# First stage of an attention and FFN layer: normalization by two token tiles shared by GpSimd and ScalarE, transposes copied by ScalarE, and eight of the second head pair's projection pieces made there

## The chip, the cores and the metric

The kernel runs on all 8 cores of one Trainium2 chip, with the same program on each core and different data. No core talks to another. The metric is device microseconds of the slowest core. TensorE (PE) multiplies matrices, VectorE (DVE), ScalarE (ACT) and GpSimd (POOL) work on elements, and SyncE (SP) issues the DMAs. PSUM is the memory that TensorE writes, in 8 banks of 128 x 512 float32.

## The reference

The input is 4 sequences of 4096 tokens with 1024 features. One layer is computed:

```python
def rmsnorm(x, w):
    var = jnp.mean(jnp.square(x), axis=-1, keepdims=True)
    return x * jax.lax.rsqrt(var + eps) * w
# attention, 16 heads of 64
x = rmsnorm(tokens, norm_w)
q = x @ Wq
k, v = jnp.split(x @ Wkv, 2, axis=-1)
sim = jnp.einsum('bhid,bhjd->bhij', q, k) * SCALE      # causal mask, softmax
out = jnp.einsum('bhij,bhjd->bhid', attn, v)
out = jax.nn.sigmoid(x @ Wg) * out                     # one gate for each head
return out @ Wout
# FFN, hidden 3072, int weights times 1/127
h = jax.nn.silu(gate) * up
# layer
x = x + _layernorm(attn_ref(_layernorm(x), ...))
x = x + _layernorm(ffn_ref(_layernorm(x), ...))
```

## The kernel before, in words

Two cores share a sequence. Each holds all 4096 tokens of it as 32 token tiles of 128, of which it owns 16 (every second one) for the queries, the output and the FFN.

**First stage.** The 32 tiles are worked on in 8 superblocks of four. SP loads a tile into one of 8 slots of `xt` (128 x 1024 float32). DVE takes its statistics: two BN_STATS of 512 columns for each tile, and one BN_AGGR. The layer norm and the RMS norm together become one scale `rs` and one shift `nmr` for each token. ACT takes the square root, DVE the reciprocal and the shift (L794, L796), and ACT writes all four normalized tiles `xn` in bf16 (L716, 4 slots). TensorE transposes a tile with 8 matmuls against an identity into a PSUM bank (L486, banks 0 to 3). DVE copies tiles 0 and 2 of a superblock from there into `xatt` (L822), ACT tiles 1 and 3 (L722).

From `xatt` come the projections of the first of the eight head pairs (called groups, g = 0 to 7). They are made in pieces of 512 columns: eight for k, eight for v, four for q (the own tiles only). A k or q piece is 8 matmuls of 512 columns (L516), a v piece 32 matmuls of 128 columns (L506). DVE casts a finished piece out of its bank into `kt`, `qt` or `vg` (L805, L807, L811). A short product (L525) gives the gates. Each engine runs its own list in order. TensorE's is: transposes of superblock s, then the pieces of superblock s - 1. DVE's is: statistics of superblock s, copies of superblock s - 1, casts of superblock s - 2. The four lists are coupled by semaphores alone:

```python
for s in range(NSB + 2):          # DVE, before
    if s < NSB:
        chain = superblock_stats(s, chain)
    ... # copies of s - 1, then casts of s - 2
```

GpSimd in this stage only multiplies weights by `norm_w` (L413, three units of 128 x 1024 for each group, L417 for the gates) and casts `Wout` (L424).

**Attention stages.** One stage for each group, of 36 batches of two score tiles. In a batch TensorE makes the scores of the next batch (L560, banks 0 to 5), then the projection units of the next group that fall to the batch (half a piece each, bank 7), then the weighted sum of the batch before (L591, bank 6). ACT takes the exponentials (L738), DVE masks and normalizes. `pieces_of` spreads the 40 units of the next group's 20 pieces evenly over the 36 batches. In the last group the output projection takes the units' place (L601).

**Rest.** GpSimd adds the residual and normalizes again for the FFN: `row_scales` (L433, L434, L437), L446, L450 and L460. The FFN runs in four chunks of 512 tokens (L676, L695). The change does not touch it.

The names that the change and the prediction touch are `superblock_stats` and the loop after `evacuate` on DVE, `project` and the loop after `gate_tiles` on TensorE, the first loop of `act_program`, the loop over WUNITS in `pool_program`, and `pieces_of`.

## Time and profile before

| what | value |
|---|---|
| median of 3 runs | 1302.34 us (1300.57 to 1374.74) |
| the profiled execution | 1301.05 us, slowest core's span 1299.5 us |
| spans of the 8 cores | 1289.9 to 1299.5 us |
| PE busy | 1209.3 us, 93% of the span |
| ACT busy | 685.5 us, 53% |
| DVE busy | 470.2 us, 36% |
| POOL busy | 239.4 us, 18% |

A share is that of the whole span and hides the stages. In the page's row of 40 slices (32.5 us each) PE's first four digits are 2788 and nearly all later ones 9, so what room TensorE has lies in the first stage. The granted clock is given there in tenths of full speed.

### The profile page before, as it was taken

What the parts mean: (1) busy time and instruction counts of PE and PEld (TensorE: products, weight loads), DVE (VectorE), ACT (ScalarE), POOL (GpSimd) and SP (SyncE); (2) the same over time, 40 slices, a digit from 0 to 9 for tenths busy, and PEclk for the clock granted to TensorE, in tenths of its full rate; (3) what the DMA queues carried; (4) which work ended last, traced back from release to release, by engine and by line L of the source; (5) the groups of instructions that cost most, each with busy time, mean ns of one, the idle gap of its engine ahead of it and who ended that gap; (6) DMA issues with size and microseconds to landing.
All of it is one profiled execution on the core that took longest, in us unless ns stands there. A gap on an engine that the chain in (4) does not pass through costs nothing.

```text
span 1299.5 us, 31096 instructions; the slowest of 8 cores (1289.9 to 1299.5 us)
## 1 busy us (share of the span) xinstructions
PE 1209.3 (93%) x12544; PEld 711.0 (55%) x12544; DVE 470.2 (36%) x949; ACT 685.5 (53%) x777; POOL 239.4 (18%) x256
## 2 busy tenths in 40 slices
PE   2788999999999999999969899999899989998997
PEld 1554675867668576776835544444344434443443
DVE  5874343243333324333336546412221222122212
ACT  4666888988888888888846621111211121112111
POOL 2022212222221213210025687200000000000000
PEclk9998999999999999999979999999999999999999
DMA  8763445535444454520032238521442144214401
GB/s 265 226 210 118 139 143 157 199 112 173 133 154 152 134 180 136 191 101 8 8 105 70 70 123 264 206 92 65 146 154 89 65 146 154 90 65 146 153 26 65
DMA packets 70668, 170.02 MB, mean 131 GB/s; under 512 B 24192, under 2 KB 24448, under 8 KB 70528
## 3 DMA queue, kind: packets, MB, share of 16 engines
q1 hardware_dynamic: 70528, 168.04, 40.3%
q8 instruction: 102, 1.67, 0.5%
q14 instruction: 38, 0.31, 0.1%
HBM read 136.55 MB, written 27.26 MB: 126 GB/s over the span
## 4 chain that ended last, share of the span: by engine, by line
PE 86%; DVE 7%; issue 3%; DMA 2%; ACT 1%; SPq 0%; DVEq 0%; ACTq 0%
PE ps L676 26%; PE ps L516 13%; PE ps L695 13%; PE ps L591 10%; PE ps L560 10%; PE ps L506 9%; PE ps L601 4%; DVE bst_sb L782 2%; DMA xt<-x 1%; DVE bsr L877 1%; DMA oall<-on 1%; DVE rg L865 1%; DVE x L885 1%; PE ps L611 0%; DVE on L869 0%
## 5 line engine op out<-in xcount | busy, mean ns | idle before, releaser
L738 ACT ACTIVATE pt<-ps 128x1024 bf16<-128x1024 f32 x576 | 528.9, 974 | 124.7 <-PE ps L560 113.6
L676 PE MATMUL ps<-x2t,gu 128*128 128x512 bf16 x1536 | 341.6, 384 | 12.2 <-DVE hT L963 11.8
L676 PEld LDWEIGHTS ps<-x2t,gu 128*128 128x128 bf16 x1536 | 151.2, 99 | 196.2 <-issue 22.7
L591 PEld LDWEIGHTS ps<-vg,pt 128*128 128x128 bf16 x4352 | 168.4, 98 | 64.0 <-issue 33.1
L516 PE MATMUL ps<-xatt,wsl 128*128 128x512 bf16 x768 | 196.8, 386 | 6.5 <-DVE kt L805 5.4
L759 ACT ACTIVATE sil<-ps 128x512 bf16<-128x512 f32 x96 | 57.0, 597 | 266.8 <-PE ps L676 266.7
L591 PE MATMUL ps<-vg,pt 128*128 128x65 bf16 x4352 | 185.4, 193 | 12.5 <-DVE on L869 10.1
L560 PE MATMUL ps<-qt,kt 64*128 64x256 bf16 (+1 forms) x2304 | 170.4, 267 | 2.7 <-ACT gates_sb L726 1.9
L695 PE MATMUL ps<-wd,hT 128*128 128x512 bf16 x768 | 166.4, 379 | 0.0
L963 DVE TENSOR_TENSOR hT<-sil,ps 128x512 bf16<-128x512 bf16 x96 | 65.8, 688 | 264.8 <-ACT sil L759 264.8
L506 PE MATMUL ps<-wsl,xatt 128*128 128x128 bf16 x2048 | 133.8, 219 | 0.3 <-DVE vg L811 0.2
L506 PEld LDWEIGHTS ps<-wsl,xatt 128*128 128x128 bf16 x2048 | 115.4, 98 | 22.4 <-issue 18.0
L695 PEld LDWEIGHTS ps<-wd,hT 128*128 128x128 bf16 x768 | 75.1, 98 | 90.6
L429 POOL CAST wbf<-stage 128x1024 bf16<-128x1024 int32 x72 | 75.4, 1048 | 247.2 <-DMA gub<-wbf 138.2
L516 PEld LDWEIGHTS ps<-xatt,wsl 128*128 128x128 bf16 x768 | 63.8, 99 | 91.5 <-issue 37.1
L560 PEld LDWEIGHTS ps<-qt,kt 64*128 64x128 bf16 x2304 | 88.8, 94 | 27.4 <-issue 2.8
L811 DVE CAST vg<-ps 128x512 bf16<-128x512 f32 x64 | 44.3, 693 | 122.0 <-PE ps L506 121.8
L805 DVE CAST kt<-ps 128x512 bf16<-128x512 f32 x64 | 44.2, 690 | 93.6 <-PE ps L516 93.6
L413 POOL TENSOR_TENSOR wsl<-stage,normw_sb 128x1024 bf16<-128x1024 f32 x24 | 45.3, 1896 | 175.0 <-DMA stage<-wqkv 175.0
L601 PE MATMUL ps<-wout_sb,oall 128*128 128x512 bf16 x256 | 61.9, 387 | 12.8 <-DMA oall<-on 9.5
L852 DVE TENSOR_TENSOR pt<-pt,masks_sb 128x512 bf16<-128x512 bf16 x128 | 59.2, 495 | 19.3 <-ACT pt L738 17.7
L486 PE MATMUL ps<-identb_sb,xn 128*128 128x128 bf16 x256 | 22.9, 253 | 33.5 <-ACT xn L716 32.6
(54 smaller groups left out, 555.3 us busy)
## 6 DMA issues: line engine op xcount, KB each, us to landing
gu<-gub SPq DMA_DIRECT2D x96, 512.0 KB, 3.6
xt<-x SPq DMA_DIRECT2D x32, 512.0 KB, 6.5
stage<-wqkv SPq DMA_DIRECT2D x24, 512.0 KB, 4.7
stage<-wgate SPq DMA_DIRECT2D x24, 512.0 KB, 5.5
stage<-wup SPq DMA_DIRECT2D x24, 512.0 KB, 5.8
gub<-wbf SPq DMA_DIRECT2D x48, 256.0 KB, 4.9
stage<-wdown SPq DMA_DIRECT2D x24, 512.0 KB, 5.5
rowbuf<-x SPq DMA_DIRECT2D x16, 512.0 KB, 4.2
```

What stands on the lines that cost most here:

```text
L429: p.tensor_copy(wbf[:, f % 2, :], stage_i[:, u % 3, :]).then_inc(w_cv, 1)
L506: i = t.matmul(bank[:, q * 128:(q + 1) * 128], xatt[:, dc, tok:tok + 128], wsl[:, g % 2, 2, dc, :], start=(dc == 0), stop=(dc == DC - 1))
L516: i = t.matmul(bank, w, rhs, start=(dc == 0), stop=(dc == DC - 1))
L560: m = t.matmul(ps[:, 2 * (tile % 3) + h, kk * nq:kk * nq + nq], kt[pr, g % 2, kb * 128:(kb + 1) * 128], qt[pr, g % 2, q0:q0 + nq], start=T ...
L591: m = t.matmul(o_block()[:, s, h, :], pt[:, tile % 6, c0:c0 + 128], vg[:, g % 2, kb, 65 * h:65 * h + 65], start=(kb == 0 and s == 0 and h ...
L601: m = t.matmul(ps[:, bank, :], oall[:, c, i * 128:(i + 1) * 128], wout[:, c, h * 512:(h + 1) * 512], start=(c == 0), stop=(c == DC - 1))
L676: m = t.matmul(ps[:, 2 * (n % 2) + w, :], gu[:, n % 4, w, dc, :], x2t[:, c, dc, :], start=(dc == 0), stop=(dc == DC - 1))
L695: m = t.matmul(ps[:, 4 + 2 * (i % 2) + half, :], hT[:, hc, k * 128:(k + 1) * 128], wd[:, hc, half * 512:(half + 1) * 512], start=(hc == 0) ...
L738: a.activation(out=dst, in_=src, func=AF.Exp, scale=0.125)._wait_ge(qk_ok, tile + 1).then_inc(exp_ok, 1)
L759: a.activation(out=sil[:, n % 2, :], in_=ps[:, 2 * (n % 2), :], func=AF.Silu, scale=DEQ).then_inc(silu_ok, 1)
L852: v.tensor_tensor(p2, p2, m, ALU.mult)._wait_ge(exp_ok, tile + 1).then_inc(mask_ok, 1)
L963: v.tensor_tensor(hT[:, hc, :], sil[:, n % 2, :], ps[:, 2 * (n % 2) + 1, :], ALU.mult).then_inc(h_ok, 1)
```

## The change

It rewrites the first stage, and moves 8 of the second group's 20 pieces into it.

- Statistics are taken and passed on by two tiles. GpSimd computes scale and shift (four small operations, one of them a power of -1/2) and normalizes the even tile of the two. ACT normalizes the odd one. The square root on ACT is gone.
- ACT copies all four transposed tiles, DVE none.
- The first three weight units are multiplied by DVE, the later ones by GpSimd between its tiles.
- Pieces of the first stage use three banks (5, 6, 7), so a piece waits for the cast of the third before it.
- k0 to k5, q0 and q1 of group 1 are made in the first stage. Its remaining 12 pieces (24 units) are spread over the 36 batches of group 0.
- SP's order of loads changes: constants later, the second group's weights between token tiles.

```diff
-PIECES_FIRST = []
-for _s in range(NSB):
-    PIECES_FIRST += [("k", _s), ("v", _s)]
-    if _s % 2:
-        PIECES_FIRST.append(("q", _s // 2))
+
+EARLY = {2: ["k0"], 3: ["k1"], 4: ["q0", "k2"], 5: ["k3"], 6: ["k4", "q1"], 7: ["k5"]}
 PIECES_NEXT = ([("k", p) for p in range(NSB)] + [("q", p) for p in range(4)]
                + [("v", p) for p in range(NSB)])
...
+PHASE1 = []
+for _s in range(NSB):
+    _own = [(0, "k", _s), (0, "v", _s)] + ([(0, "q", _s // 2)] if _s % 2 else [])
+    PHASE1.append((_own, [(1, e[0], int(e[1])) for e in EARLY.get(_s, ())]))
+PORDER = [q for _own, _early in PHASE1 for q in _own + _early]
+NP1 = len(PORDER)
+FILL = {}
...
+    FILL[_g] = [(_g, k, p) for k, p in PIECES_NEXT if (_g, k, p) not in PORDER[:NP1]]
+    PORDER += FILL[_g]
+PINDEX = {q: n for n, q in enumerate(PORDER)}
+
+
+def pieces_done(g, kinds):
+
+    return max(n for q, n in PINDEX.items() if q[0] == g and q[1] in kinds) + 1
...
+NDVE_UNITS = 3
+UNIT_BY_TILES = {3: 3, 5: 4, 6: 5, 8: 6}
+
+UNIT_BY_LOAD = {3: (0, 1, 2), 6: (3,), 9: (4,), 11: (5,), 13: (6,)}
...
+    todo = 2 * len(FILL[g + 1])
+    u0, u1 = (-(-todo * k // BATCHES_PER_GROUP) for k in (b, b + 1))
+    return [(FILL[g + 1][u // 2], u % 2) for u in range(u0, u1)]
...
-        def piece_bank(g, n):
-            return 5 if g == 0 and n % 2 else 7
+        def piece_bank(n):
+            return 5 + n % 3 if n < NP1 else 7
...
+            for t in range(NTILE):
                 if t >= 8:
-                    sp.wait_ge(xn_ok, t - 7)
+                    wait_normalized(sp, t - 8)
                 sp.dma_start(out=xt[:, t % 8, :], in_=x_tile(t)).then_inc(x_ld[t % 8], 16)
-                if t == 7:
-                    load_unit(3)
...
+                if t == 1:
+                    sp.dma_start(out=identb[:], in_=identb_in).then_inc(ident_in, 16)
+                elif t == 3:
+                    sp.dma_start(out=normw[:], in_=normw_in).then_inc(normw_ld, 16)
+                elif t == 7:
+                    sp.dma_start(out=masks[:], in_=masks_in).then_inc(masks_ld, 16)
+                for u in UNIT_BY_LOAD.get(t, ()):
+                    load_unit(u)
...
+            p.wait_ge(normw_ld, 16)
+            chain = 0
+            for n in range(NTILE // 2):
+                p.wait_ge(stats_ok, n + 1)
+                p.tensor_scalar(ve[:, n, :], mv[:, n, :, 1], 1.0 + EPS_R, EPS_R * EPS_L,
+                                ALU.mult, ALU.add)
+                p.tensor_scalar(nm[:, n, :], mv[:, n, :, 0], -1.0, None,
+                                ALU.mult).then_inc(pool_chain, 1)
+                p.wait_ge(pool_chain, chain + 1)
+                p.tensor_tensor(rs[:, n, :], ve[:, n, :], minus_half[:],
+                                ALU.pow).then_inc(pool_chain, 1)
+                p.wait_ge(pool_chain, chain + 2)
+                p.tensor_tensor(nmr[:, n, :], nm[:, n, :], rs[:, n, :],
+                                ALU.mult).then_inc(rs_ok, 1)
+                chain += 2
+                tile = 2 * n
+                if tile >= 4:
+                    p.wait_ge(tp_ok, tile - 3)
+                p.tensor_scalar(xn[:, tile % 4, :], xt[:, tile % 8, :], nm[:, n, 0:1],
+                                rs[:, n, 0:1], ALU.add, ALU.mult).then_inc(xn_even, 1)
+                if n in UNIT_BY_TILES:
+                    convert(UNIT_BY_TILES[n])
+            for u in range(NFIRST_UNITS, len(WUNITS)):
+                convert(u)
...
-                    if n == 0:
-                        t.wait_ge(w_cv, WINDEX[("w", g, 2)] + 1)
-                    if g == 0:
-                        if n >= 2:
-                            t.wait_ge(proj_ev, seq - 1)
-                    else:
-                        t.wait_ge(proj_ev, seq)
+                    if kind == "k" and p == 0:
+                        wait_converted(t, WINDEX[("w", g, 2)])
+                    if n >= NP1:
+                        t.wait_ge(proj_ev, n)
+                    elif n >= 3:
+                        t.wait_ge(proj_ev, n - 2)
...
             for s in range(NSB + 1):
                 if s < NSB:
                     for k in range(4):
                         transposes(4 * s + k)
                 if s >= 1:
-                    t.wait_ge(xatt_even, 2 * s)
-                    t.wait_ge(xatt_odd, 2 * s)
-                    for n, (kind, p) in enumerate(PIECES_FIRST):
-                        if (p if kind != "q" else 2 * p + 1) == s - 1:
-                            project(0, n, 0)
-                            project(0, n, 1)
-                    gate_tiles(s - 1)
+                    t.wait_ge(xatt_ok, 4 * s)
+                    own, early = PHASE1[s - 1]
+                    for piece in own:
+                        project(piece, 0)
+                        project(piece, 1)
+                    if s >= 2:
+                        gate_tiles(s - 2)
+                    if s == NSB:
+                        gate_tiles(s - 1)
+                    for piece in early:
+                        project(piece, 0)
+                        project(piece, 1)
 
             def scores(b):
                 g, nb = divmod(b, BATCHES_PER_GROUP)
                 if nb == 0:
-                    t.wait_ge(proj_ev, NPIECE * g + (NKQ if g else NPIECE))
+                    t.wait_ge(proj_ev, pieces_done(g, "kq"))
                 if b == 0:
                     t.wait_ge(gate_exp, 1)
+                elif b == 1:
+                    t.wait_ge(proj_ev, NP1)
...
             for s in range(NSB):
-                sl = s % 2
-                a.wait_ge(stats_ok, s + 1)
-                if s >= 2:
-                    a.wait_ge(rs_ok, s - 1)
-                a.activation(out=sd[:, sl, :], in_=mv[:, sl, :, 1], func=AF.Sqrt,
-                             scale=1.0 + EPS_R, bias=eps[:, 0:1]).then_inc(sd_ok, 1)
-                a.wait_ge(rs_ok, s + 1)
-                for k in range(4):
-                    t = 4 * s + k
-                    if t >= 4:
-                        a.wait_ge(tp_ok, t - 3)
-                    a.activation(out=xn[:, t % 4, :], in_=xt[:, t % 8, :], func=AF.Identity,
-                                 scale=rs[:, sl, k:k + 1],
-                                 bias=nmr[:, sl, k:k + 1]).then_inc(xn_ok, 1)
...
+                for tile in (4 * s + 1, 4 * s + 3):
+                    n = tile // 2
+                    a.wait_ge(rs_ok, n + 1)
+                    if tile >= 4:
+                        a.wait_ge(tp_ok, tile - 3)
+                    a.activation(out=xn[:, tile % 4, :], in_=xt[:, tile % 8, :],
+                                 func=AF.Identity, scale=rs[:, n, 1:2],
+                                 bias=nmr[:, n, 1:2]).then_inc(xn_odd, 1)
+                for tile in range(4 * s, 4 * s + 4):
+                    a.wait_ge(tp_ok, tile + 1)
+                    a.copy(xatt[:, :, tile * 128:(tile + 1) * 128],
+                           tp_bank(tile).rearrange("p (d c) -> p d c", d=DC)
+                           ).then_inc(xatt_ok, 1)
 
...
-            def superblock_stats(s, chain):
...
+            def two_tile_stats(n, chain):
+                for k in range(2):
+                    tile = 2 * n + k
+                    v.wait_ge(x_ld[tile % 8], 16 * (tile // 8 + 1))
                     for hf in range(2):
-                        i = v.bn_stats(bst[:, 2 * k + hf, :],
-                                       xt[:, t % 8, hf * 512:(hf + 1) * 512])
+                        i = v.bn_stats(bst[:, 4 * (n % 2) + 2 * k + hf, :],
+                                       xt[:, tile % 8, hf * 512:(hf + 1) * 512])
                 i.then_inc(dve_chain, 1)
                 v.wait_ge(dve_chain, chain + 1)
...
+                for k in range(2):
+                    b0 = 4 * (n % 2) + 2 * k
+                    i = v.bn_aggr(mv[:, n, k, :], bst[:, b0:b0 + 2, :])
                 i.then_inc(stats_ok, 1)
...
-                v.reciprocal(rs[:, sl, :], sd[:, sl, :]).then_inc(dve_chain, 1)
-                v.wait_ge(dve_chain, chain + 2)
-                v.scalar_tensor_tensor(nmr[:, sl, :], mv[:, sl, :, 0], -1.0, rs[:, sl, :],
-                                       ALU.mult, ALU.mult).then_inc(rs_ok, 1)
-                return chain + 2
-
-            def evacuate(g, n):
-                kind, p = (PIECES_FIRST if g == 0 else PIECES_NEXT)[n]
-                bank = ps[:, piece_bank(g, n), :]
-                v.wait_ge(proj_ok, NPIECE * g + n + 1)
+                return chain + 1
+
...
             for s in range(NSB + 2):
+                pieces = sum(PHASE1[s - 2], []) if s >= 2 else []
                 if s < NSB:
-                    chain = superblock_stats(s, chain)
-                if 1 <= s <= NSB:
-                    for k in (0, 2):
-                        t = 4 * (s - 1) + k
-                        v.wait_ge(tp_ok, t + 1)
-                        v.tensor_copy(xatt[:, :, t * 128:(t + 1) * 128],
-                                      tp_bank(t).rearrange("p (d c) -> p d c", d=DC)
-                                      ).then_inc(xatt_even, 1)
-                if s >= 2:
-                    for n, (kind, p) in enumerate(PIECES_FIRST):
-                        if (p if kind != "q" else 2 * p + 1) == s - 2:
-                            evacuate(0, n)
+                    chain = two_tile_stats(2 * s, chain)
+                for piece in pieces[0:2]:
+                    evacuate(piece)
+                if s < NSB:
+                    chain = two_tile_stats(2 * s + 1, chain)
+                if s == 0:
+                    v.wait_ge(normw_ld, 16)
+                    for u in range(NDVE_UNITS):
+                        v.wait_ge(w_ld[u % 3], 16)
+                        scale_unit(v, WUNITS[u], stage[:, u % 3, :]).then_inc(w0_cv, 1)
+                for piece in pieces[2:]:
+                    evacuate(piece)
```

DVE's list in the first stage, before the change. A superblock here reads statistics of four tiles, scale and shift, two copies, then casts; `bst_sb` holds the partial statistics, `kt`, `vg` and `qt` the finished pieces:

```order
L782 BN_STATS bst_sb<-xt 128x6 x8
L789 BN_AGGR mv_sb<-bst_sb 128x2 x4
L794 RECIPROCAL rs_sb<-sd_sb 128x4
L796 SCALAR_TENSOR_TENSOR nmr_sb<-mv_sb,rs_sb 128x4
L822 COPY xatt<-ps 128x8x128 x2
L805 CAST kt<-ps 128x512
L811 CAST vg<-ps 128x8x64
L807 CAST qt<-ps 128x512
```

And with the change, the same place (superblock 5, whose casts are those of superblock 3 and of one early piece):

```order
L829 BN_STATS bst_sb<-xt 128x6 x4
L835 BN_AGGR mv_sb<-bst_sb 128x2 x2
L845 CAST kt<-ps 128x512
L851 CAST vg<-ps 128x8x64
L829 BN_STATS bst_sb<-xt 128x6 x4
L835 BN_AGGR mv_sb<-bst_sb 128x2 x2
L847 CAST qt<-ps 128x512
L845 CAST kt<-ps 128x512
```

The copies and the small operations have left DVE. The casts of k and v now stand between the two halves of the statistics, where they stood behind all of them.

TensorE's list from the transposes of the last superblock to the first scores, before the change (`identb_sb` marks transposes, `wgh_sb` gates, `qt,kt` scores):

```order
L486 MATMUL ps<-identb_sb,xn 128x128 x32
L516 MATMUL ps<-xatt,wsl 128x512 x8
L506 MATMUL ps<-wsl,xatt 128x128 x32
L525 MATMUL ps<-wgh_sb,xatt 128x16 x16
L516 MATMUL ps<-xatt,wsl 128x512 x8
L506 MATMUL ps<-wsl,xatt 128x128 x32
L516 MATMUL ps<-xatt,wsl 128x512 x8
L525 MATMUL ps<-wgh_sb,xatt 128x16 x16
L560 MATMUL ps<-qt,kt 128x256 x4
```

And with the change:

```order
L536 MATMUL ps<-identb_sb,xn 128x128 x32
L565 MATMUL ps<-xatt,wsl 128x512 x8
L555 MATMUL ps<-wsl,xatt 128x128 x32
L574 MATMUL ps<-wgh_sb,xatt 128x16 x16
L565 MATMUL ps<-xatt,wsl 128x512 x24
L555 MATMUL ps<-wsl,xatt 128x128 x32
L565 MATMUL ps<-xatt,wsl 128x512 x8
L574 MATMUL ps<-wgh_sb,xatt 128x16 x32
L565 MATMUL ps<-xatt,wsl 128x512 x8
L616 MATMUL ps<-qt,kt 128x256 x4
```

Two early pieces (16 of the 24 matmuls in one row) stand ahead of the last superblock's own pieces, and one (the last row of 8) between the gates and the first scores.

## Rows read from the trace of the kernel before

**Rows 1.** The page, the chain that ended last: share of the span by engine
```profile
PE 86%; DVE 7%; issue 3%; DMA 2%; ACT 1%; SPq 0%; DVEq 0%; ACTq 0%
```

**Rows 2.** Busy time by stretch: two superblock rounds, then group 0's stage
```profile
core 3: us, PE busy (x) PEld busy (x) DVE busy (x) ACT busy (x) POOL busy (x), PEclk, DMA share, GB/s
49.70:58.50 8.80, 5.96 (x91) 4.78 (x87) 7.91 (x19) 4.59 (x6) 0.00 (x0) 1.00 0.58 178
58.50:69.60 11.10, 9.23 (x97) 6.56 (x98) 8.67 (x21) 9.10 (x10) 0.00 (x0) 0.85 0.82 223
...
103.10:185.80 82.70, 78.66 (x1182) 53.88 (x1184) 32.48 (x59) 67.57 (x74) 19.40 (x16) 0.96 0.43 136
```

**Rows 3.** Timeline of one round: start us, us, engine, line, operation, [idle before <-releaser]
```profile
49.68 4.83 DVE L782 BATCH_NORM_STATS2 bst_sb<-xt 128x6 f32<-128x512 f32 x8
...
54.69 0.43 DVE L789 BATCH_NORM_AGGREGATE mv_sb<-bst_sb 128x2 f32<-128x12 f32 x4 [0.17 <-DVE bst_sb L782]
...
57.92 0.68 DVE L811 CAST vg<-ps 128x512 bf16<-128x512 f32 x1
58.52 1.87 DVE L782 BATCH_NORM_STATS2 bst_sb<-xt 128x6 f32<-128x512 f32 x3
```

**Rows 4.** Timeline, the ends: superblock 0's v piece, superblock 6's, then the first scores
```profile
35.95 1.95 PE L506 MATMUL ps<-wsl,xatt 128*128 128x128 bf16 x32
...
93.17 1.95 PE L506 MATMUL ps<-wsl,xatt 128*128 128x128 bf16 x32
...
95.23 0.69 DVE L811 CAST vg<-ps 128x512 bf16<-128x512 f32 x1 [1.10 <-PE ps L506]
...
100.60 0.55 PE L525 MATMUL ps<-wgh_sb,xatt 128*128 128x16 bf16 x16
103.06 0.83 PE L560 MATMUL ps<-qt,kt 64*128 64x256 bf16 x12 [1.90 <-ACT gates_sb L726]
```

**Rows 5.** Chain in order of time: start us, us, what; TensorE cold, then warm
```profile
27.49 1.25 ACT xn L716
28.98 1.01 PE ps L486 x8
...
33.39 2.72 PE ps L516 x8
...
89.80 1.80 PE ps L486 x32
91.61 1.73 PE ps L516 x8
93.33 1.79 PE ps L506 x32
```

**Rows 6.** Timeline of the residual stage: statistics' end, then GpSimd's scale and normalization
```profile
777.54 0.21 DVE L880 BATCH_NORM_AGGREGATE mvr<-bsr 128x2 f32<-128x12 f32 x1
777.91 0.23 POOL L433 TENSOR_SCALAR veps<-mvr 128x1 f32<-128x1 f32 x1 [2.01 <-DVE mvr L880]
...
778.57 0.57 POOL L437 TENSOR_TENSOR rsr<-veps,minus_half 128x1 f32<-128x1 f32 x1
...
779.38 1.20 POOL L460 TENSOR_SCALAR xn<-x,nmean,rsr 128x1024 bf16<-128x1024 f32 x1 [0.24 <-POOL rsr L437]
```

**Rows 7.** Groups by line: out<-in, shapes, count | busy us, mean ns | idle before
```profile
L460 POOL TENSOR_SCALAR xn<-x,nmean,rsr 128x1024 bf16<-128x1024 f32 x16 | 19.1, 1196 | 11.5 <-PE ps L611 9.4 <-POOL rsr L437 1.8 <-DVE mvr L880 0.2
L450 POOL TENSOR_TENSOR x<-x,rowbuf 128x1024 f32<-128x1024 f32 x16 | 38.1, 2384 | 21.4 <-DMA rowbuf<-x 11.7 <-DVE mvr L880 7.0 <-POOL x L446 2.7
L955 DVE TENSOR_TENSOR rowbuf<-rowbuf,x 128x1024 f32<-128x1024 f32 x16 | 19.6, 1226 | 23.2 <-ACT rowbuf L748 23.2
```

**Rows 8.** Timeline of TensorE in group 0: one batch, scores, half a piece, weighted sum
```profile
160.66 0.61 PE L560 MATMUL ps<-qt,kt 64*128 64x256 bf16 x8
161.20 1.07 PE L506 MATMUL ps<-wsl,xatt 128*128 128x128 bf16 x16
162.10 0.67 PE L591 MATMUL ps<-vg,pt 128*128 128x65 bf16 x16
```

More of the change, by code:

```diff
@@ L99, in pieces_of @@
         return []
-    u0 = UNITS_BY_BATCH[b - 1] if b else 0
-    return [(g + 1, u // 2, u % 2) for u in range(u0, UNITS_BY_BATCH[b])]
+    todo = 2 * len(FILL[g + 1])
+    u0, u1 = (-(-todo * k // BATCHES_PER_GROUP) for k in (b, b + 1))
+    return [(FILL[g + 1][u // 2], u % 2) for u in range(u0, u1)]
 def build_program():
@@ L264, in o_block, with wait_converted, wait_normalized, scale_unit @@
             return ps[:, 6, 0:260].rearrange("p (s h c) -> p s h c", s=2, h=2)
-        def piece_bank(g, n):
-            return 5 if g == 0 and n % 2 else 7
+        def piece_bank(n):
+            return 5 + n % 3 if n < NP1 else 7
+        def wait_converted(eng, u):
+            if u < NDVE_UNITS:
+                eng.wait_ge(w0_cv, u + 1)
+            else:
+                eng.wait_ge(w_cv, u + 1 - NDVE_UNITS)
+        def wait_normalized(eng, tile):
+            eng.wait_ge(xn_odd if tile % 2 else xn_even, tile // 2 + 1)
+        def scale_unit(eng, what, src):
+            if what[0] == "w":
+                dst, n = wsl[:, what[1] % 2, what[2]], 128
+            else:
+                dst, n = wgh_sb[:], H
+            return eng.tensor_tensor(dst, src[:, 0:DC * n].rearrange("p (d c) -> p d c", d=DC),
+                                     normw[:].unsqueeze(2).broadcast_to([128, DC, n]), ALU.mult)
         @block.sync
@@ L462, in normalized @@
                 return chain
-            chain = 0
             for i in range(NOWN - 2):
@@ L477, in transposes @@
             def transposes(tile):
[L478 removed]
+                wait_normalized(t, tile)
                 if tile >= 4:
[L480 to L483 removed]
+                    t.wait_ge(xatt_ok, tile - 3)
                 bank = tp_bank(tile)
@@ L905, in dve_program @@
                     chain = normalize_slot(*slot_of(b - 2), chain)
-                for g, n, half in pieces_of(b):
+                for piece, half in pieces_of(b):
                     if half == 1:
-                        evacuate(g, n)
+                        evacuate(piece)
                 nb = last_pair_batch(b)
```

114 lines of the change are left out of this document (39 added, 75 removed).

## The prediction

> **What bounds the kernel now.** I read the page's chain of waits first, then busy time by stretch, then the timeline of the first stage. TensorE holds 86% of the chain and DVE 7% [rows 1]. In the stage of group 0 TensorE is busy for 78.66 of 82.70 us and ACT for 67.57 [rows 2], so TensorE sets its length and ACT follows 15 us behind. In the first stage neither does: in a round of one superblock TensorE is busy for 5.96 of 8.80 us or 9.23 of 11.10 (the granted clock fell to 0.85 there), DVE for 7.91 and 8.67 [rows 2]. What sets the pace is a ring of waits. In the round without a q piece DVE starts its statistics at 49.68 and again at 58.52 [rows 3], with scale, copies and casts between. In the round with one, a q piece waits for a bank and DVE waits for the q piece, which makes 11.10.
>
> The stage has landmarks that the change keeps: the end of superblock 0's v piece at 35.95 + 1.95 = 37.90 us, the end of superblock 6's at 95.12, the first scores at 103.06 [rows 4]. So six rounds take 57.2 us now (9.5 each) and the tail 7.9.
>
> **The change, first stage.** I follow the new lists in the order that they stand in. DVE casts k and v of superblock s - 2 *between* the two halves of the statistics of superblock s. TensorE transposes superblock s before it makes k and v of s - 1. So there is a new ring: end of v(s-2), its cast, statistics of tiles 2 and 3 of superblock s, GpSimd's scale, normalization, their transposes, k(s-1), v(s-1). Its links:
>
> - v's end to the start of its cast 0.11 us (95.12 to 95.23 [rows 4]), and 0.60 from there to the statistics (57.92 to 58.52 [rows 3]).
> - Statistics of two tiles: half of 4.83, a wait of 0.17, half of 0.43 [rows 3], together 2.8.
> - Handoff to GpSimd 0.16 (777.75 to 777.91); first operation to the power 0.66; the power and its wait 0.57 + 0.24 [rows 6]. Then a product of 128 x 2, which the trace does not have: the nearest rows are 0.23 for a small operation with a scalar and 0.57 for the power [rows 6]. I take 0.30, nearer the first, as it is plain arithmetic, and 0.07 behind it. Then GpSimd's normalization, 1.20 [rows 6]. Beside it ACT does the odd tile: 0.16 and 1.25 [rows 5], done 0.2 us later, which the first tile's transposes hide. Together 3.2.
> - Handoff to TensorE 0.24 (28.74 to 28.98), two tiles' transposes 0.90 (half of 1.80), k 1.73, v 1.79 [rows 5]: 4.7.
>
> Sum: 0.7 + 2.8 + 3.2 + 4.7 = **11.4 us a round**. TensorE's own work in it is four transposes 1.8, k and v 3.5, gates 0.5, and q or early pieces up to 3.5: 9.3. So the ring, not TensorE, sets the pace. DVE has 8 us of work in it, GpSimd 6.1 and up to 1.9 for a weight unit, ACT 2 x 1.25 and four copies of 1.0: all fit. The early pieces within the six rounds cost nothing: they stand behind v and ahead of the transposes, where TensorE otherwise waits. The root on ACT and DVE's copies go, but what comes late next is the second half of the statistics. Six rounds: 68.4 instead of 57.2, **+11.2**.
>
> *Start of the rounds.* From the first of superblock 1's normalizations to superblock 0's k piece it is 27.49 to 33.39 now, 5.9 us, four tiles one behind another on ACT and four cold transposes. With the change two engines share them, and the last two tiles need 3.4 us from their statistics and 2 x 1.01 for cold transposes [rows 5]; the loads stand in nearly the same order. Between no gain and 3 us earlier I take the middle, **-1.5**.
>
> *Cold TensorE.* Cold, a tile's transposes take 1.01 instead of 0.45 and a k piece 2.72 instead of 1.73 [rows 5]: 2.1 us more in a ring. TensorE would idle 6 us in the first ring (nothing early yet), 3.9 in the next two, 2.1 in the last three. Bounds: none of six cold, 0; all cold, 12.6. I take one whole and two halves, rounded down: **+3**. In rows 2 a round with only 1.9 us idle in all fell to a granted clock of 0.85.
>
> *Tail.* From v of superblock 6 to the scores: gates 0.5, two early pieces 3.46, k, v, q 5.25, two gates 1.0, then ACT's table and exponential of the gates, 101.15 to 103.06 = 1.9 [rows 4], which hides the last early piece. Together 12.1 against 7.9: **+4.2**. The wait on the last early piece's cast before the second batch's scores lies under the first batch's (0.83).
>
> *SP.* Loads of later tiles now wait behind weight units. Unit 6 waits for the gates' unit, which GpSimd multiplies after its fourth pair of tiles; TensorE asks for that group's weights only three rounds later. At 11.4 us for four tiles SP has slack (the DMA share was 0.58 and 0.82 in rounds of 8.8 and 11.1 [rows 2]). Cost nothing; without that slack a round would be as long as its loads, shorter than the ring still.
>
> First scores: -1.5 + 11.2 + 3 + 4.2 = 16.9 us later, near 120 us.
>
> **The change, group 0.** Sixteen of 40 units leave it. A unit takes 161.20 to 162.10 = 0.90 us of TensorE's list [rows 8]: 14.4 us, to 68.3. But ACT is busy for 67.57 there [rows 2], so the two limits meet. Batches with a unit need 2.05 of TensorE (0.54 + 0.90, and 0.61 for a weighted sum, whose 0.67 runs into the next scores [rows 8]), those without 1.15, while ACT needs 1.9 in each; the ring of score banks lets only part of it average out, and the waits at the slots' ends stay. Bounds: 68 and 75 us; I take 71, as ACT idles some 3 us before its first full batches: **-11.7**. Later groups keep their 40 units and the rest of the program its work: 0.
>
> **Sum.** 16.9 - 11.7 = +5.2 on the profiled execution's 1301.05, 1306.3. The median shown lies 1.3 higher: **1307 us**, 0.4% slower, which counts as no change. A measurement here tells about 2% (26 us) from no change.
>
> **A rule against the change.** GpSimd's one-input normalization takes 1.20 us, as fast as ACT's 1.25, but its two-input sum 2.38, where DVE's takes 1.23 [rows 5 to 7]. The Trainium skill, GPSIMD Engine Reference, "3. Performance versus the Vector engine", holds that ordinary elementwise work runs about half as fast on GpSimd as on VectorE; the trace agrees for two inputs (1.94 times) and not for one. By that rule the normalization would take twice DVE's 1.23, and each ring about 1.2 us more, +7 in all.
>
> **Rivals.**
>
> 1. *TensorE sets the pace.* If statistics and scale are done before TensorE gets to them (some link shorter, or DVE ahead), a round is TensorE's 9.3 us: six take 55.8, -1.4 instead of +11.2, and TensorE stays warm. Then -1.5 - 1.4 + 4.2 - 11.7 = -10.4: 1292. For it: TensorE has up to 3.9 of 11.4 us free, and all the work that DVE and ACT lost. Against: the order of DVE's list leaves no way past the cast of v.
> 2. *GpSimd slower than in the residual stage.* The normalization at the price of the row nearest above, 2.38 [rows 7]: 6 x 1.2 = +7, 1314. Against: the same form ran at 1.20 beside DVE's statistics [rows 6].
> 3. *The clock stays low (the other side).* Place: transposes, k and v in each ring. If idle of 2 to 4 us a round is enough to hold the clock at the lower of its two levels (1.2 for 2.4 GHz), the 4.4 us of them double in six rounds, +26.5 instead of +3: 1331, 2.2% slower. It decides if the rounds with early pieces are cold too. For it: 0.85 in a round that idled less [rows 2]. Against: the round before it idled 2.84 of 8.80 us at a granted clock of 1.00 [rows 2], and with the change there is one wait a round, not several.
> 4. *Group 0 falls to its floor* and the rest as in 1: 67 us, -15.7, start -3: 1286.
>
> **Chances.** Forecast 0.58, its own range 1299 to 1316 (start 1.5, product 1.5, clock -3 and +5, group 0 3 to 4 either way). TensorE's pace 0.18, slow GpSimd 0.10, low clock 0.06, the floor 0.05; 0.03 for more than these. Range 1290 to 1321, which leaves out the floor, the low clock and the outer part of the others. Only the low clock passes 2% slower: 0.06. Nothing reaches 26 us faster but several at once: 0.03. Within 2%: 0.91.
>
> **What the changed profile would show.** Right: starts of the first scores near 120 us; statistics starting 0.6 us after each cast of v; 11 to 12 us from one v piece to the next; TensorE waiting for GpSimd's `xn` each round, about 2 us in the late ones; group 0 from its first to group 1's scores 68 to 75 us with ACT busy for over 90%. Wrong: rounds under 10 us or a wait on loads in them (the ring misread), GpSimd's normalization over 1.3, first scores before 110 or past 128, group 0 still above 78.

## The result and the profile after

| | before | after |
|---|---|---|
| median of the runs, us | 1301.5 | 1314.7 |
| profiled execution, us | 1301.05 | 1313.06 |
| its span, us (slowest core) | 1299.5 (3) | 1311.5 (4) |
| first scores, median of 8 cores | 101.8 | 123.7 |
| attention, from there to its last scores, median of 8 cores | 648.8 | 639.8 |
| the first product of the FFN, from its first matmul to its last, median of 8 cores | 487.8 | 487.2 |

The ratio to the kernel before is 1.0099, with a 95% interval of 1.0072 to 1.0126: slower by 1%, inside the 2% that count as no change. (The median of before is that of four runs beside those of after.) The forecast was 1307: the time lies in its range, 7.7 us above it. Each of the two medians is over four executions of which one is slow, with one die at a lower clock (1374.7 and 1360.5 us); over the fast ones alone they are 1300.6 and 1313.1, and differences of totals below go by such medians.

The page of the changed kernel, its span, busy times and chain by engine (the chain line answers to [rows 1]):

```profile
span 1311.5 us, 31149 instructions; the slowest of 8 cores (1302.6 to 1311.5 us)
...
PE 1214.4 (93%) x12544; PEld 713.2 (54%) x12544; DVE 460.3 (35%) x918; ACT 675.6 (52%) x768; POOL 276.1 (21%) x333
...
PE 85%; DVE 5%; issue 3%; DMA 2%; ACT 2%; POOL 1%; SPq 0%; DVEq 0%; POOLq 0%; ACTq 0%
...
L536 PE MATMUL ps<-identb_sb,xn 128*128 128x128 bf16 x256 | 22.1, 253 | 42.9 <-POOL xn L478 42.5
```

The same group in the kernel before:

```profile
L486 PE MATMUL ps<-identb_sb,xn 128*128 128x128 bf16 x256 | 22.9, 253 | 33.5 <-ACT xn L716 32.6
```

The transposes wait 42.5 us in all, and what ended those waits is now GpSimd's normalized tile, where it was ACT's. More than half of either sum lies ahead of the rounds (22.8 and 24.6 us before 36 us, while the first tiles are loaded); in the rounds it is 19.7 us against 8.0, and 5.0 more before for casts. TensorE's chain share hardly moved; the page alone would not tell where 12 us went.

The ring from one v piece to the next, as the timeline of the changed kernel has it late in the first stage (core 4: start us, us, engine, line, operation, [idle before <-releaser]; rows of other instructions between are left out):

```profile
76.93 0.69 DVE L851 CAST vg<-ps 128x512 bf16<-128x512 f32 x1 [1.50 <-PE ps L555]
77.54 2.46 DVE L829 BATCH_NORM_STATS2 bst_sb<-xt 128x6 f32<-128x512 f32 x4
80.10 0.28 DVE L835 BATCH_NORM_AGGREGATE mv_sb<-bst_sb 128x2 f32<-128x12 f32 x2
80.54 0.19 POOL L464 TENSOR_SCALAR ve_sb<-mv_sb 128x2 f32<-128x2 f32 x1 [6.89 <-DVE mv_sb L835]
...
81.16 0.71 POOL L469 TENSOR_TENSOR rs_sb<-ve_sb,minus_half 128x2 f32<-128x2 f32 x1
...
82.01 0.19 POOL L472 TENSOR_TENSOR nmr_sb<-nm_sb,rs_sb 128x2 f32<-128x2 f32 x1
82.19 1.19 POOL L478 TENSOR_SCALAR xn<-xt,nm_sb,rs_sb 128x1024 bf16<-128x1024 f32 x1
83.64 1.05 PE L536 MATMUL ps<-identb_sb,xn 128*128 128x128 bf16 x16 [2.06 <-POOL xn L478]
84.53 1.89 PE L565 MATMUL ps<-xatt,wsl 128*128 128x512 bf16 x8
86.25 1.95 PE L555 MATMUL ps<-wsl,xatt 128*128 128x128 bf16 x32
...
88.31 0.69 DVE L851 CAST vg<-ps 128x512 bf16<-128x512 f32 x1 [1.09 <-PE ps L555]
```

Read it downward: each row starts within half a microsecond of the end of the one above, through three engines, and the last is the first again, 11.38 us later. DVE had waited 1.50 us for the v piece when it started the cast, with the statistics behind it in its own list.

An earlier ring, and one later than the above, in the same timeline of TensorE:

```profile
56.85 1.86 PE L536 MATMUL ps<-identb_sb,xn 128*128 128x128 bf16 x16 [3.80 <-POOL xn L478]
58.51 3.47 PE L565 MATMUL ps<-xatt,wsl 128*128 128x512 bf16 x8
61.82 1.95 PE L555 MATMUL ps<-wsl,xatt 128*128 128x128 bf16 x32
...
95.02 1.15 PE L536 MATMUL ps<-identb_sb,xn 128*128 128x128 bf16 x16 [2.06 <-POOL xn L478]
95.97 3.52 PE L565 MATMUL ps<-xatt,wsl 128*128 128x512 bf16 x8
...
124.22 0.51 PE L616 MATMUL ps<-qt,kt 64*128 64x256 bf16 x8
```

Here the eight matmuls of a k piece take 3.47 and 3.52 us, not 1.89: the clock was at the lower of its two levels, 1.2 instead of 2.4 GHz. The wait ahead of the warm ring (at 83.64) and the one ahead of the cold ring at 95.02 are the same 2.06 us. The ends of the v pieces of superblocks 0 to 6 are 36.22, 50.03, 63.77, 76.82, 88.20, 101.27 and 112.65: rings of 13.8, 13.7, 13.05, 11.4, 13.07 and 11.4, 76.4 together. Two are warm and four have a cold k piece (3.15 to 3.56 us). Six of the other seven cores have four such rings too, and core 3 has five.

Busy time by stretch, the rounds and then the stage of group 0 (answers to [rows 2]):

```profile
core 4: us, PE busy (x) PEld busy (x) DVE busy (x) ACT busy (x) POOL busy (x), PEclk, DMA share, GB/s
36.00:100.00 64.00, 46.36 (x457) 30.57 (x455) 36.60 (x76) 30.09 (x30) 30.48 (x53) 0.84 0.56 177
124.20:195.80 71.60, 64.35 (x1117) 47.93 (x1116) 25.64 (x51) 64.58 (x73) 17.17 (x14) 0.98 0.50 155
```

In the rounds TensorE idles 17.6 of 64 us and every other engine is busy for under 60%: nothing is full, the ring is the limit. In group 0's stage ACT is now busy for 64.58 of 71.60 us, 90%, and TensorE for the same.

Tally by landmark on the two profiled cores, after against before: superblock 0's v piece -1.7, six rings 76.4 against 57.2, +19.2; tail 11.57 against 7.94, +3.6; group 0 71.6 against 82.7, -11.1. Together +10.1 at the first scores behind group 0's last weighted sum (195.86 against 185.78), where the stage of group 0 is taken to end throughout. The other 1.9 of the 12.0 lie in the rest of the program and between two different cores.

### The profile page after: what moved, and what is told of

The parts are those of the page before. It is cut to its first block, busy times and chain, and to the rows that moved or that the text cites. A ratio compares the mean times of both kernels' runs of the same rounds, so it can differ in the third digit from the quotient of the medians.

```text
span 1311.5 us, 31149 instructions; the slowest of 8 cores (1302.6 to 1311.5 us)
## 1 busy us (share of the span) xinstructions
PE 1214.4 (93%) x12544; PEld 713.2 (54%) x12544; DVE 460.3 (35%) x918; ACT 675.6 (52%) x768; POOL 276.1 (21%) x333
## 4 chain that ended last, share of the span: by engine, by line
PE 85%; DVE 5%; issue 3%; DMA 2%; ACT 2%; POOL 1%; SPq 0%; DVEq 0%; POOLq 0%; ACTq 0%
PE ps L732 26%; PE ps L751 13%; PE ps L565 13%; PE ps L616 10%; PE ps L647 10%; PE ps L555 9%; PE ps L657 4%; DVE bst_sb L829 1%; DMA xt<-x 1%; ACT pt L788 1%; DMA oall<-on 1%; DVE bsr L919 1%; PE ps L536 1%; DVE rg L907 1%; POOL xn L478 1%
## 5 line engine op out<-in xcount | busy, mean ns | idle before, releaser
L732 PE MATMUL ps<-x2t,gu 128*128 128x512 bf16 x1536 | 341.7, 384 | 11.9 <-DVE hT L1005 11.5
L647 PE MATMUL ps<-vg,pt 128*128 128x65 bf16 x4352 | 186.0, 194 | 18.1 <-DVE on L911 14.4
L751 PEld LDWEIGHTS ps<-wd,hT 128*128 128x128 bf16 x768 | 75.1, 98 | 90.7
L303 POOL TENSOR_TENSOR wsl<-stage,normw_sb 128x1024 bf16<-128x1024 f32 x21 | 39.8, 1896 | 108.0 <-DMA stage<-wqkv 108.0
L536 PE MATMUL ps<-identb_sb,xn 128*128 128x128 bf16 x256 | 22.1, 253 | 42.9 <-POOL xn L478 42.5
```

What stands on the lines that cost most here:

```text
L647: m = t.matmul(o_block()[:, s, h, :], pt[:, tile % 6, c0:c0 + 128], vg[:, g % 2, kb, 65 * h:65 * h + 65], start=(kb == 0 and s == 0 and h ...
L732: m = t.matmul(ps[:, 2 * (n % 2) + w, :], gu[:, n % 4, w, dc, :], x2t[:, c, dc, :], start=(dc == 0), stop=(dc == DC - 1))
L751: m = t.matmul(ps[:, 4 + 2 * (i % 2) + half, :], hT[:, hc, k * 128:(k + 1) * 128], wd[:, hc, half * 512:(half + 1) * 512], start=(hc == 0) ...
```

## Experiments

**Theories.** The ring: the first stage is paced by the chain through the cast of v, one for one with whatever lies in it, and the cold clock in it is most of what was not foreseen. Against it: TensorE's own work paces the stage, and the loss is the cold clock alone; or GpSimd's share is too slow in itself. The experiments stand in the order in which they build on one another; the short name of each is behind its number. Experiments 1 to 4 ran on one chip, 5 to 8 on a second, 9 and 10 on a third, each with the kernel before beside them (medians 1300.9, 1301.8 and 1302.6).

**1 (e1). Casts behind the statistics** (the ring cut)

```diff
-                for piece in pieces[0:2]:
-                    evacuate(piece)
                 if s < NSB:
                     chain = two_tile_stats(2 * s + 1, chain)
+                for piece in pieces[0:2]:
+                    evacuate(piece)
```

> DVE takes both halves of a superblock's statistics before the casts of k and v; all else is as in the changed kernel. Theory (a ring through the cast of v sets the round, 11.4 us warm and up to 13.8 us with a cold TensorE): the ring is cut, a round falls to TensorE's own 9.3 us, the six rounds to some 56 to 60 us instead of 76.4, and first scores come near 105 us instead of 124. The total falls by 16 to 20 us, to about 1296, below the kernel before. Rival 1 (loads or GpSimd set the round): the rounds stay above 11 us and the total within 3 us of the changed kernel's 1314.7. Rival 2 (TensorE is cold for another reason than the ring's wait): the rounds fall only to 11 us, the total to about 1310.

Measured: 1291.1 us, ratio to the kernel before 0.993 (0.9884 to 0.9976), 22 us less than the changed kernel. The timeline of a late round (core 0):

```profile
67.83 2.42 DVE L829 BATCH_NORM_STATS2 bst_sb<-xt 128x6 f32<-128x512 f32 x4
...
70.55 0.64 DVE L845 CAST kt<-ps 128x512 bf16<-128x512 f32 x1
...
71.11 0.68 DVE L851 CAST vg<-ps 128x512 bf16<-128x512 f32 x1
...
72.66 1.20 POOL L478 TENSOR_SCALAR xn<-xt,nm_sb,rs_sb 128x1024 bf16<-128x1024 f32 x1
73.35 1.95 PE L536 MATMUL ps<-identb_sb,xn 128*128 128x128 bf16 x32
75.14 1.89 PE L565 MATMUL ps<-xatt,wsl 128*128 128x512 bf16 x8
76.86 1.95 PE L555 MATMUL ps<-wsl,xatt 128*128 128x128 bf16 x32
```

The statistics now start while TensorE is still at v (67.71 to 69.66), all 32 transposes of a superblock run as one group of 1.95 us without a wait, and the late rounds are 9.2, 9.2 and 9.2 us, the 9.3 of TensorE's own work in the prediction. The first scores come at 99.5, 24 us sooner in the median of the cores, and the rest is as it was. No instruction was taken out, and GpSimd's work is the same, so neither the amount of GpSimd's work nor TensorE's paced the changed kernel: GpSimd counts only as a link of the ring, which experiment 10 measures.

**2 (e2). Changed kernel without early pieces**

```diff
-EARLY = {2: ["k0"], 3: ["k1"], 4: ["q0", "k2"], 5: ["k3"], 6: ["k4", "q1"], 7: ["k5"]}
+EARLY = {}
```

> No piece of the second group is made in the first stage; it is otherwise the changed kernel. Theory (early pieces lie in the ring's wait and cost only the 5.2 us behind the last ring, less the 1.9 us under the gates): the six rings stay 11.4 us warm, cold at least as often, so 76 to 82 us; first scores 3 to 5 us earlier at best; group 0's stage grows from 71.6 to about 82. Total 1318 to 1326. Rival (the early pieces lengthen the rounds): the rounds fall by some 1.5 us each, 9 us in all, and the total is no slower than the changed kernel's.

Measured: 1339.2 us, 1.0251 (1.0177 to 1.0325). The rings are 13.1 to 14.0 us, all cold, 81.9 for six in the middle core; the tail is 7.5. On cores 0 and 1 group 0 takes 79.2 and 77.6, but on cores 2 to 7 87.4 to 90.7, for a reason that no theory had. Busy time by stretch on core 2, the columns as above:

```profile
36.00:120.00 84.00, 55.33 (x560) 38.37 (x560) 39.74 (x82) 34.96 (x35) 37.04 (x62) 0.78 0.48 149
120.00:280.00 160.00, 154.93 (x2034) 101.66 (x2032) 55.90 (x109) 117.28 (x128) 35.91 (x29) 0.81 0.44 133
280.00:400.00 120.00, 118.37 (x1859) 84.14 (x1857) 44.18 (x99) 101.62 (x113) 27.52 (x23) 1.00 0.47 145
```

For 160 us behind the first stage TensorE is busy for 97% and its granted clock is still 0.81, between the two levels; then it is 1.00. On cores 4 and 5 that clock is there in the rounds already:

```profile
core 4: us, PE busy (x) PEld busy (x) DVE busy (x) ACT busy (x) POOL busy (x), PEclk, DMA share, GB/s
74.00:82.00 8.00, 4.93 (x61) 3.51 (x59) 6.38 (x14) 1.08 (x1) 2.50 (x5) 0.81 0.37 122
132.00:210.00 78.00, 76.24 (x1046) 52.01 (x1045) 24.00 (x50) 59.02 (x65) 15.01 (x12) 0.81 0.46 129
212.00:280.00 68.00, 66.22 (x997) 45.10 (x994) 25.29 (x57) 56.98 (x64) 16.83 (x14) 1.00 0.48 141
```

The total expected, 1318 to 1326, missed by this. One of the four executions has no core with a mean granted clock below 0.97, as against 0.95 to 0.96 on four to six cores of the others, and it took 1321.2 us, inside what was expected: 8 us more than the changed kernel. Experiment 5 prices the early pieces without the ring.

**3 (e3). TensorE kept busy through the waits** (matmuls on the identity matrix, ahead of the second two tiles' transposes)

```diff
                     for k in range(4):
+                        if k == 2 and s >= 2:
+                            for _ in range(48 if s < 5 else 24):
+                                t.matmul(ps[:, 4, 256:384], identb[:], identb[:],
+                                         start=True, stop=True)
                         transposes(4 * s + k)
```

> In each ring from superblock 2 on TensorE makes matmuls of 128 columns on the identity, read by nobody, while it waits for tile 3 of four: 48 in the first three rings, 24 in the later. Theory (2 us of a ring is the cold clock): the first k piece behind the transposes takes 1.9 us instead of 3.5, all rings are 11.4 to 11.6 us, six take 69 us instead of 76.4, and the total falls by 6 to 8 us to about 1307. Rival (the price of the idle is not the clock's): rings as before, total the same or up to 3 us more.

Measured: 1308.4 us, 1.0049 (1.0032 to 1.0065). TensorE in a ring (core 4):

```profile
66.46 1.05 PE L536 MATMUL ps<-identb_sb,xn 128*128 128x128 bf16 x16 [0.77 <-POOL xn L478]
67.35 1.89 PE L565 MATMUL ps<-xatt,wsl 128*128 128x512 bf16 x8
69.07 1.95 PE L555 MATMUL ps<-wsl,xatt 128*128 128x128 bf16 x32
```

The transposes still wait for GpSimd, the k piece is warm, and the rings are 13.1 (the first, where nothing was added) and then 11.4 five times. So the ring of the prediction is 11.4 with TensorE warm, and the cold clock that this took away costs the changed kernel some 5 us of its total (1313.1 against 1308.4) and 7.1 ahead of the first scores (123.7 against 116.6 in the middle core).

**4 (e4). GpSimd's normalization for the second two tiles of a superblock made twice** (the first time into a buffer that nobody reads then)

```diff
+                if n % 2 and n >= 5:
+                    p.tensor_scalar(pt[:, n % 6, :], xt[:, tile % 8, :], nm[:, n, 0:1],
+                                    rs[:, n, 0:1], ALU.add, ALU.mult).then_inc(pool_chain, 1)
+                    chain += 1
+                    p.wait_ge(pool_chain, chain)
                 p.tensor_scalar(xn[:, tile % 4, :], ...
```

> GpSimd makes its normalization of the second pair of tiles in each ring twice (the first into a buffer that nobody reads), 1.2 us and a wait of 0.2 more in each of six rings. Theory (GpSimd's normalization is a link of the ring): each ring grows by 1.4 us, 8.4 in all, the total by 8 to 10 us to about 1323. Rival (it stands beside the ring and ACT's odd tile or DVE sets it): no change beyond 1 us.

Measured: 1332.2 us, 1.0242 (1.021 to 1.0274); 1323 was expected. The rings are 14.0 to 15.6 on the slowest core, and the granted clock of 0.81 is back, on all eight cores, on six of them from within the first stage on:

```profile
core 0: us, PE busy (x) PEld busy (x) DVE busy (x) ACT busy (x) POOL busy (x), PEclk, DMA share, GB/s
78.00:210.00 132.00, 119.52 (x1578) 82.74 (x1583) 50.22 (x103) 84.73 (x94) 42.90 (x51) 0.81 0.46 132
214.00:290.00 76.00, 74.39 (x1169) 53.10 (x1172) 27.53 (x60) 65.77 (x72) 18.18 (x15) 1.00 0.48 154
```

The ring grew, but in the total clock and ring cannot be told apart in this run. Core 0 has three rings wholly in that stretch, with 2.27 us for a k piece instead of 1.89: 13.6 each, against 12.8 for the same ring with TensorE warm in experiment 10.

**5 (e5). Experiments 1 and 2 together**

> Casts behind both halves of the statistics, and no early pieces. Once the ring is cut, TensorE sets the round (9.2 us each in the run with early pieces), so an early piece costs its full 1.8 us in the first stage. Theory (early pieces are then worth about nothing: group 0's stage was 71 to 72 us with them and 77.6 to 79.2 without on the cores that kept their clock): rounds near 8 us, first scores near 91 us instead of 99.5, group 0 78 us instead of 72, its end 1 to 4 us earlier, total 1287 to 1291. Rival (the prediction's term, 11.7 us for eight pieces): group 0 back at 82.7, total 1294 or more.

Measured: 1293.7 us, 0.9934 (0.9918 to 0.9951). Group 0 in this kernel (core 3), and in that of experiment 1 (core 0):

```profile
93.40:172.70 79.30, 76.01 (x1180) 53.44 (x1180) 30.42 (x61) 67.59 (x74) 19.25 (x16) 1.00 0.51 147
```

```profile
99.50:171.90 72.40, 65.59 (x1116) 48.46 (x1116) 25.55 (x52) 64.62 (x73) 17.22 (x15) 0.95 0.51 152
```

With the early pieces it has sixty-four matmuls fewer and 10.4 us less of TensorE's busy time, but the stage is 6.9 us shorter on these two cores, and ACT is busy for 64.62 of its 72.40. One core's stage is a rough measure, though: over the eight cores it is 77.7 to 82.7 in the kernel before, and core 3 of [rows 2] is the longest. By medians of eight cores group 0 takes 80.4 before, 79.2 here and 70.7 in experiment 1: the pieces are worth 8.5 there, and only 1.2 of the gain is there without them. They cost 6.3 ahead of the first scores (99.6 against 93.3), as TensorE holds the late rounds. So they are worth 2.2 us at the end of group 0 and some 2.5 of the total, neither nothing, as the theory had it, nor the rival's 11.7.

**6 (e6). Experiment 1 with five early pieces instead of eight**

```diff
-EARLY = {2: ["k0"], 3: ["k1"], 4: ["q0", "k2"], 5: ["k3"], 6: ["k4", "q1"], 7: ["k5"]}
+EARLY = {2: ["k0"], 3: ["k1"], 4: ["q0", "k2"], 5: ["k3"]}
```

> Casts behind both halves of the statistics, and five early pieces (k0 to k3, q0), none of them behind the last round of TensorE's list. Theory (an early piece costs nothing where the round is held by DVE or loads, and 1.8 us where TensorE holds it or in the tail): tail 7.5 us instead of 11.6, rounds 8 to 9.2, group 0 74 to 75; total 1286 to 1290, the lowest of all. Rival (TensorE holds every round, and group 0 grows as much as the stage shrinks): the same as with eight, 1291.

Measured: 1290.6 us, 0.9903 (0.9884 to 0.9923). By medians of eight cores the first five pieces take group 0 from 79.2 to 73.2, the last three on to 70.7, and those three cost 4.5 us in the tail (11.56 against 7.06). Group 0 ends at 168.8, 1.6 us ahead of experiment 1; the intervals of the two totals overlap, so no gain is shown. What the slowest core (7) meets in its first rounds:

```profile
36.00:54.00 18.00, 14.76 (x150) 10.49 (x150) 13.27 (x28) 11.51 (x12) 14.40 (x22) 0.81 1.00 315
61.70:89.30 27.60, 27.60 (x324) 19.10 (x321) 19.59 (x41) 18.72 (x18) 16.78 (x30) 1.00 0.45 140
```

At first the DMA engines are busy for 100% and move 315 GB/s, and its second ring takes 13.1 us: the loads of x and of weights very likely hold these rounds, though no run took a load away to show it. Later TensorE works 27.60 of 27.60 us. There the kernel has reached what stands beneath the ring.

**7 (e7). Experiments 2 and 3 together**

> No early pieces, casts where the changed kernel has them, and matmuls that nobody reads in each ring's wait (48 in the first three, 24 later). The kernel without early pieces had rings of 13.1 to 14.5 us and a granted clock of 0.81 for the 180 us behind them on six of eight cores. Theory A (that long low clock follows from the cold rings): rings 11.4, tail 7.5, group 0 78, granted clock 1.00 behind the stage on all cores, total 1307 to 1312. Theory B (it is a matter of the chip or of the moment): rings 11.4 to 12, but the granted clock near 0.8 behind the stage again on most cores, total 1325 or more.

Measured: 1334.7 us, 1.0258 (1.0238 to 1.0278). The added matmuls were too few for the longer waits that are there without early pieces: rings of 11.4 and of 13 to 13.9 stand side by side, so it is no warm kernel. Cores 0, 1, 4 and 5 have the clock of 0.81 (on core 1 over 124 to 234 us, and 1.00 over 240 to 280) and need 88 to 89 us for group 0; core 2 has 1.00 throughout that stretch and needs 79.1. Its six rings take 75.3 us, those of core 1 78.3. So neither of the two theories was put to the test: both spoke of a warm kernel.

**8 (b1). Kernel before, with three banks for the first stage's pieces** (the wait of [rows 2]'s second round)

```diff
-            return 5 if g == 0 and n % 2 else 7
+            return 5 + n % 3 if g == 0 else 7
...
-                        if n >= 2:
-                            t.wait_ge(proj_ev, seq - 1)
+                        if n >= 3:
+                            t.wait_ge(proj_ev, seq - 2)
```

> The kernel before, with the first stage's pieces in three banks (5, 6, 7) instead of two, so q no longer waits for the cast of k; this is one part of the change done alone. Theory (of the 11.1 us of a round with q, 2.2 come from q's wait for a bank and DVE's wait for q): rounds with q fall from 11.1 to 9.4 us, the others stay 8.8; three to four such rounds save 5 to 7 us, total 1294 to 1297. Rival (statistics and copies hold those rounds anyway): within 1.5 us of 1301.

Measured: 1300.0 us, 0.9999 (0.997 to 1.0028). The expected gain of 5 to 7 us did not come. TensorE in a round with a q piece (core 3):

```profile
56.38 2.15 PE L486 MATMUL ps<-identb_sb,xn 128*128 128x128 bf16 x16 [0.53 <-ACT xn L716]
58.33 3.62 PE L516 MATMUL ps<-xatt,wsl 128*128 128x512 bf16 x8
```

The k piece runs at the lower clock for all of its 3.62 us. Waits that were spread over a round now stand nearer together, ahead of the transposes; the rings are 7.6, 8.8, 11.9, 7.4, 13.1 and 7.4, 56.3 in all against 57.2 on this core. In the middle core they are 54.5 against 57.0, so some 2.5 us were gained there, which the total's interval is too wide to show.

**9 (e8). Experiment 1 with 32 added matmuls in the rounds of superblocks 2 and 3**

> Casts behind both halves of the statistics, eight early pieces, and 32 matmuls that nobody reads ahead of the third tile's transposes in the rounds of superblocks 2 and 3 alone, where loads make TensorE wait. Theory (the k piece behind those waits ran cold, 3.6 instead of 1.9 us): one or two rounds 1.7 us shorter, total 2 to 3 us under the same kernel without them (1291.1), 1288 to 1290. Rival (the loads set these rounds, so a warmer TensorE only waits longer): the same as without, within 1 us.

Measured: 1290.8 us, 0.9917 (0.9901 to 0.9934), as experiments 1 and 6. Over 36 to 60 us on core 0 TensorE is busy for 22.98 us instead of 19.07 and the DMA engines for 0.90 of the time; the first scores of the middle core come at 99.7 us instead of 99.6. The clock does not hold these rounds; that leaves the loads.

**10 (e9). Experiment 4 kept warm** (48 added matmuls a ring, 40 in the last ones)

> GpSimd's second normalization in each ring, as in the run with that alone, and TensorE kept warm with matmuls that nobody reads (48 in the rings of superblocks 2 to 4, 40 later). Theory (the ring's slope is one to one, and the rest of that run's 18 us was clock): the late rings are 11.4 + 1.4 = 12.8 us each, no granted clock of 0.81 behind the stage, total 8 to 9 us above the kept-warm run's 1308.4, 1315 to 1318. Rival (a late tile costs more than its delay, by a second wait): late rings above 13.3 us with a warm TensorE, total 1322 or more.

Measured: 1317.6 us, 1.0123 (1.0106 to 1.0139). The timeline (core 4):

```profile
95.08 2.40 PE L591 MATMUL ps<-identb_sb 128*128 128x128 bf16 x40
95.86 1.19 POOL L479 TENSOR_SCALAR pt<-xt,nm_sb,rs_sb 128x1024 bf16<-128x1024 f32 x1
...
97.23 1.19 POOL L483 TENSOR_SCALAR xn<-xt,nm_sb,rs_sb 128x1024 bf16<-128x1024 f32 x1 [0.18 <-POOL pt L479]
98.68 1.05 PE L541 MATMUL ps<-identb_sb,xn 128*128 128x128 bf16 x16 [1.21 <-POOL xn L483]
```

One more operation of 1.19 with its wait of 0.18 stands in the ring, and the warm rings are 12.8 instead of 11.4: 1.4 us in, 1.4 us out. The clock of 0.81 is gone too (0.99 over 126 to 286 us), and the total is 14.6 us below that of experiment 4.

## Why the prediction was right, and which of its steps were not

The direction and the ring hold; the sum was +5.2 and the profiled executions give +12.0. That the total still lies in the range owes something to the width of the range: one term missed by 5 us. (The last addition gives 1307.6 rather than 1307, and the 1.3 in it came of a median of three with 1374.7 among them, not of the kernel.)

- **Ring, 11.4 a round: right.** 11.38 by the timeline, 11.4 five times in experiment 3, one for one with what is put in it (experiment 10), and gone when the cast is moved (experiment 1). Of its links the power took 0.71 instead of 0.57 (it works on 128 x 2 here and on 128 x 1 in [rows 6]), and the product 0.19 instead of 0.30: they cancel. Statistics start 0.61 us after a cast of v starts, and late transposes wait 2.06 us, as forecast.
- **Cold TensorE, +3: the step that failed.** It measured +8.0 (76.4 - 68.4). The price of a cold ring was right as a sum, 2.1 against 1.7 to 2.4, but not in its parts: the k piece alone costs 1.6 (3.5 instead of 1.9) where I had 1.0, and the transposes 0.1 to 0.8 where I had 1.1. The count was wrong: four of six, among them one whose wait was no longer than a warm one's. The row to hold against it was in [rows 2], 0.85 with 1.9 us of idle, and I let the 1.00 of the round before outweigh it. In kind the rival of the low clock happened; in size, two thirds of its rings, at 2 and not at 4 us each.
- **Start -1.5 and tail +4.2: right**, -1.7 and +3.6 measured.
- **Group 0, -11.7: right in size, wrong in its reason.** It measured -11.1 here, -11.0 by medians of eight cores (80.4 to 69.5), and -9.0 for the whole of attention in the median core. I put all of it down to 14.4 us of TensorE's work. Experiment 5 against 1 gives those pieces 8.5; 1.2 come without them, and 1.2 more lie between experiment 1 and the changed kernel. The steady group 1 takes 76.5 before, so group 0 held some 4 us of its own, and 6 on the core of [rows 2], that I took for standing work; where in it they lay was not taken apart. The limit named for it, ACT, is busy for 64.58 of 71.60 us and fits what came: five pieces give 1.2 us each and the last three 0.8, where each takes 1.8 of TensorE's list. No run made ACT's share smaller to show it.
- **Rest of the program, 0:** 1.9 on two different cores; in the medians the first product of the FFN differs by 0.6.
- **The rivals.** TensorE's pace fails as stated (DVE's list has no way past the cast), and experiment 1 is that rival made true, at 1291.1 against the 1292 worked out for it, though partly by chance: its first rounds are held by loads, which it didn't foresee. The slower GpSimd fails, though its 1314 is nearly the time measured: the normalization takes 1.19 us, so the total alone would have spoken for the wrong cause. The GPSIMD Engine Reference of the Trainium skill ("3. Performance versus the Vector engine") gives a two-input add 1.96 times VectorE's time and puts that down to its two inputs. The trace agrees (1.94 times, [rows 7]); the prediction drew that rule too wide when it held it against a one-input form, which takes 1.19 us, and again twice in a row in experiment 10.

Cutting the ring beats both kernels: experiments 1, 6 and 9 lie at 1290.6 to 1291.1, 0.7 to 1.0% under the kernel before, which still counts as no change at 2% though their intervals exclude 1, and those intervals don't tell the three apart. The change's idea was sound but for the place of two casts. What the early pieces add once the ring is cut is small, some 2 to 3 us by the totals (experiment 1 against 5, whose intervals overlap).

## What to carry to other kernels

Before work is split over more engines, write down the ring that each engine's own order closes: an instruction that waits (here a cast of v) holds everything behind it in its list, and if the next round's input is behind it, all links add up while every engine looks half idle. Put what waits on a round behind what feeds the next one. And count what a wait costs twice, as idle time and as a cold TensorE behind it: experiment 8 shortened some waits and joined others, and its k pieces behind the joined ones took 3.62 us instead of 1.89. Last, compare a stage by the median of the cores: one core's group 0 says 82.7 where eight say 80.4.

## What the runs showed of the hardware

In the profiles of three kernels, all with rounds in which the granted clock kept changing between the lower level and 1.00, a third value stands beside these two: 0.81. A k piece took 2.27 us under it instead of 1.89 (experiment 4), a unit 1.05 instead of 0.90 (experiment 2). It struck cores 2 to 7 in experiment 2, all eight in 4, and 0, 1, 4 and 5 in 7: pairs of neighbours, where the two of a pair met it within 0.3 us of each other. It first appears inside the first stage on some cores (at 50 us on core 4 of experiment 2) and behind it on others (at 120 us on core 2 of the same run). From its first appearance to its end it is 159 to 162 us on every core struck, with times at the lower level between where it began in the first stage. It ends while TensorE is as busy as before, over 90% of the time (on core 4 of experiment 2 for 98% ahead of the end and 97% behind it), so a fall in that load doesn't end it.

Without a trace the mark is a core's mean granted clock, 0.95 to 0.96 with it and 0.97 or more without. Eleven of the twelve executions of experiments 2, 4 and 7 have it, on two to eight cores, and none of experiments 3 and 10. Yet single ones of other kernels do: one of experiment 1 (1308.5 us, cores 4 and 5), one of experiment 8 (1316.5, cores 0 and 1) and one of the kernel before (1316.6, cores 6 and 7). So long waits in the first stage go with it, and matmuls that fill them go with its absence (experiment 10 is 14.6 us below 4, though on another chip). But the waits of the changed kernel did not bring it in its profile, and experiment 1, whose late rounds have no such waits, is not safe from it. What sets it off is open: no run tells whether the number of the waits, their order or something outside the kernel decides.
